# One-core transformer chain: the feed-forward transpose of the last layer moved by one step, with its tail reordered

## The diff under test

It moves y3 of tile i-4 to step i, behind the first score group and ahead of the mT transpose, and the ScalarE copy and the GpSimd mix with it; y3 and mT exchange places in bank 6. The copy waits for mT's transpose. The end of the loop and the tail of all four engines are reordered: rk of tile 5 and wo3 of tile 6 go between the two parts of pv3 of tile 7, the mixes of tiles 5 and 6 are GpSimd's (tile 6 was VectorE's), and tile 7's part 0 and tile 5's rk use their ordinary banks.

```diff
@@ -1645,7 +1645,7 @@
-    y3_psum, mT_psum = bank[6][:, P:2 * P], bank[6][:, 0:64].bitcast(BF16)
+    y3_psum, mT_psum = bank[6][:, 0:P], bank[6][:, P:P + 64].bitcast(BF16)
     rk3_psum, xT3_psum = bank[6][:, 0:2 * P], bank[6][:, 2 * P:3 * P]
     fv3_psum, q3_psum, wo3_at = bank[0][:, 0:P], bank[6][:, 0:P], bank[7][:, 2 * P:3 * P]
@@ -1653,23 +1653,23 @@
         return [0 <= t < TILES for t in ts]
+    def end1(i):
+        return (S["mt_psum"], i) if i - 1 < TILES else (S["y_psum"], 2 * TILES + i - 3)
+
     def end2(i):
         return (S["xt_psum"], 2 + 3 * TILES + i + 2) if i + 1 < TILES else (S["f3_rk"], i - 3)
-    def end3(i):
-        return (S["y_psum"], 2 * TILES + i - 2) if i >= 3 else (S["q_psum"], TILES + i + 2)
-
     def pe_free1(pe, i):
         pe.wait_ge(S["q_sb"], TILES + min(i + 1, TILES))
-        if i >= 4:
-            pe.wait_ge(S["y_sb"], 2 * TILES + i - 3)
     def pe_free2(pe, i):
         if i == 0:
             pe.wait_ge(S["q_sb"], TILES + 1)
         if 1 <= i <= TILES:
             pe.wait_ge(S["mt_sb"], i)
+        if i >= 4:
+            pe.wait_ge(S["y_sb"], 2 * TILES + i - 3)
     def pe_free3(pe, i):
         if i >= 4:
@@ -1701,8 +1701,6 @@
     def act_q3(act, t):
         act.wait_ge(S["q_psum"], TILES + t + 1)
-        if t >= 2:
-            act.wait_ge(*end3(t - 1))
         if t >= 3:
             act.wait_ge(S["sr_psum"], t - 2)
         act.activation(qT[:, t % 3, :], q3_psum, ACT.Identity, bias=bq_s[:, :], scale=SCALE[3]).then_inc(S["q_sb"], 1)
@@ -1745,9 +1743,6 @@
     LAST = TILES - 1
-    def pv3_at(t, part):
-        return bank[1][:, 0:C] if (t, part) == (LAST, 0) else bank[7][:, part * C:(part + 1) * C]
-
     def pe_pv3(pe, t, part):
         if part == 1:
             pe.wait_ge(S["ex3"], 3 * t + 3)
@@ -1755,13 +1750,9 @@
                 pe.wait_ge(S["xupd"], BASE3)
             else:
                 pe.wait_ge(S["o3"], t)
-            if t == LAST:
-                pe.wait_ge(S["xupd"], BASE3 + t)
         else:
             pe.wait_ge(S["xupd"], BASE3 + t)
-            if t == LAST:
-                pe.wait_ge(S["max3"], 3 * TILES)
-        o = pv3_at(t, part)
+        o = bank[7][:, part * C:(part + 1) * C]
         b = t // TPB
         for j in range(4):
             for r in range(4):
@@ -1780,11 +1771,11 @@
         dve.wait_ge(S["rc3"], t + 1)
         if t >= 2:
             dve.wait_ge(S["wo3_psum"], t - 1)
-        dve.tensor_tensor(oT[t % 2], pv3_at(t, 0), rden[t % 2], ALU.mult).then_inc(S["o3"], 1)
+        dve.tensor_tensor(oT[t % 2], bank[7][:, 0:C], rden[t % 2], ALU.mult).then_inc(S["o3"], 1)
     def pe_wo3(pe, t):
         pe.wait_ge(S["o3"], t + 1)
-        if t < LAST - 1:
+        if t < LAST:
             pe.wait_ge(S["rc3"], t + 2)
         pe.matmul(bank[5][:, 0:P] if t == LAST else wo3_at, oT[t % 2], w("wo3"), start=True, stop=True).then_inc(S["wo3_psum"], 1)
@@ -1811,7 +1802,10 @@
     def act_y3(act, t):
         b, i = divmod(t, TPB)
-        act.wait_ge(S["y_psum"], 2 * TILES + t + 1)
+        if t >= LAST - 1:
+            act.wait_ge(S["y_psum"], 2 * TILES + t + 1)
+        else:
+            act.wait_ge(*end1(t + 4))
         act.activation(YT[:, b, 1 + i * P:1 + (i + 1) * P], bank[2][:, 0:P] if t == LAST else y3_psum, ACT.Copy).then_inc(S["y_sb"], 1)
     mu2 = w128_sb[:, W128["muR"][0] + GROUP_SHIFT[3]:W128["muR"][0] + GROUP_SHIFT[3] + 2]
@@ -1834,16 +1828,15 @@
         b, i = divmod(t, TPB)
         dve.wait_ge(S["y_sb"], 2 * TILES + t + 1)
         dve.wait_ge(S["f3_rk"], t - 1)
-        dve.wait_ge(S["f3_b"], t)
         before, now = YT[:, b, i * P:(i + 1) * P], YT[:, b, 1 + i * P:1 + (i + 1) * P]
         dve.tensor_tensor(PC[:, t % 2, 0:C], now, before, ALU.subtract).then_inc(S["f3_a"], 1)
-        dve.wait_ge(S["f3_a"], t + 7)
+        dve.wait_ge(S["f3_a"], 2 * t + 1)
         for m in range(2):
             last = dve.scalar_tensor_tensor(ys[:, t % 2, m * C:(m + 1) * C], PC[:, t % 2, 0:C], mu2[:, m:m + 1], before, ALU.mult, ALU.add)
         last.then_inc(S["f3_b"], 1)
     def rk_psum(t):
-        return bank[3][:, 0:2 * P] if t == LAST else bank[4][:, 0:2 * P] if t == LAST - 2 else rk3_psum
+        return bank[3][:, 0:2 * P] if t == LAST else rk3_psum
     def pe_f3_rk(pe, t):
         pe.wait_ge(S["f3_b"], t + 1)
@@ -1851,7 +1844,7 @@
         pe.matmul(rk_psum(t)[:, C:2 * C], ys[:, t % 2, 0:C], w("wr"), start=True, stop=True).then_inc(S["f3_rk"], 1)
     def act_f3(act, t):
-        if t >= LAST - 2:
+        if t >= LAST - 1:
             act.wait_ge(S["f3_rk"], t + 1)
         else:
             act.wait_ge(*end2(t + 4))
@@ -1909,6 +1902,8 @@
             if s3:
                 pe_s3(pe, i, 0)
             pe_free1(pe, i)
+            if y:
+                pe_y3(pe, i - 4)
             if st:
                 pe_mt(pe, i - 1)
             if pv:
@@ -1933,35 +1928,41 @@
                 pe_f3_v(pe, i - 4)
             if after:
                 pe_q3(pe, i + 1)
-            if wo:
-                pe_y3(pe, i - 3)
-            if i == TILES:
-                pe_wo3(pe, 6)
             if st:
                 pe_sr(pe, i - 1)
-
-        pe_warm(pe, bank[1], 1)
+        i = TILES + 1
+        pe_free1(pe, i)
+        pe_y3(pe, 5)
+        pe_warm(pe, bank[1], 2)
         pe_pv3(pe, 7, 1)
+        pe_free2(pe, i)
+        pe_f3_rk(pe, 5)
+        pe_wo3(pe, 6)
         pe_pv3(pe, 7, 0)
+        pe_f3_v(pe, 5)
+        pe_warm(pe, bank[1], 2)
+        pe_free3(pe, i)
         pe_y3(pe, 6)
         pe_wo3(pe, 7)
-        pe_f3_rk(pe, 5)
-        pe_warm(pe, bank[7], 2)
-        pe_f3_v(pe, 5)
-        pe_warm(pe, bank[7], 2)
+        pe_warm(pe, bank[1], 5)
+        pe_free2(pe, i + 1)
+        pe_f3_rk(pe, 6)
+        pe_warm(pe, bank[1], 2)
         pe_y3(pe, 7)
-        pe_f3_rk(pe, 6)
-        pe_warm(pe, bank[7], 1)
+        pe_warm(pe, bank[1], 2)
+        pe_f3_v(pe, 6)
+        pe_warm(pe, bank[1], 2)
         pe_f3_rk(pe, 7)
-        pe_f3_v(pe, 6)
-        pe_warm(pe, bank[7], 2)
+        pe_warm(pe, bank[1], 2)
         pe_f3_v(pe, 7)
     def act_attention3(act):
         act.activation(table[:, :], half[:, :], ACT.Exp)
-        for i in range(1, TILES + 1):
-            _, st, _, wo, y = tiles(i, i - 1, i - 2, i - 3, i - 4)
+        for i in range(1, TILES + 2):
+            _, st, _, _, y = tiles(i, i - 1, i - 2, i - 3, i - 4)
             after = i + 1 < TILES
+            if y:
+                act_y3(act, i - 4)
             if st:
                 act_mt(act, i - 1)
             if y:
@@ -1974,16 +1975,12 @@
                 act_st(act, i - 1)
             if after:
                 act_q3(act, i + 1)
-            if wo:
-                act_y3(act, i - 3)
             if st:
                 act_sr(act, i - 1)
         act_y3(act, 6)
-        act_f3(act, 5)
-        act_f3_square(act, 5)
-        act_y3(act, 7)
         act_f3(act, 6)
         act_f3_square(act, 6)
+        act_y3(act, 7)
         act_f3(act, 7)
         act_f3_square(act, 7)
@@ -2012,19 +2009,17 @@
                 dve_nhl(dve, i)
             if pv:
                 dve_o3(dve, i - 2)
-            if i == TILES:
-                dve_xupd3(dve, 6)
-                dve_f_stats(dve, 3, 6)
             if y:
                 dve_f3_out(dve, i - 4)
+        dve_rden(dve, 7)
+        dve_xupd3(dve, 6)
+        dve_f_stats(dve, 3, 6)
+        dve_o3(dve, 7)
         dve_f3_apply(dve, 6)
-        dve_rden(dve, 7)
-        dve_o3(dve, 7)
+        dve_f3_out(dve, 5)
         dve_xupd3(dve, 7)
         dve_f_stats(dve, 3, 7)
-        dve_f3_mix(dve, 6)
         dve_f3_apply(dve, 7)
-        dve_f3_out(dve, 5)
         dve_f3_mix(dve, 7)
         dve_f3_out(dve, 6)
         dve_f3_out(dve, 7)
@@ -2032,18 +2027,19 @@
     def pool_attention3(pool):
         pool_ln(pool, ln_index(3, 2))
         for i in range(1, TILES + 1):
-            wo = 0 <= i - 3 < TILES
+            _, _, _, wo, y = tiles(i, i - 1, i - 2, i - 3, i - 4)
+            if y:
+                pool_f3_mix(pool, i - 4)
+            if i + 1 < TILES:
+                pool_xbias(pool, 3, i + 1)
             if wo:
                 pool_f_ln(pool, 3, i - 3)
                 pool_f3_apply(pool, i - 3)
             if i + 2 < TILES:
                 pool_ln(pool, ln_index(3, i + 2))
-            if i == TILES:
-                pool_f_ln(pool, 3, 6)
-            if wo:
-                pool_f3_mix(pool, i - 3)
-            if i + 1 < TILES:
-                pool_xbias(pool, 3, i + 1)
+        pool_f3_mix(pool, 5)
+        pool_f_ln(pool, 3, 6)
+        pool_f3_mix(pool, 6)
         pool_f_ln(pool, 3, 7)
     with nc.Block() as block:
```

## The program it belongs to

```python
def _L3_xattn_ref(x, context, w_q, b_q, w_k, b_k, w_v, b_v, w_o, b_o):
    ...
    scores = jnp.einsum('bqhd,bkhd->bhqk', q, k) * scale
    weights = jax.nn.softmax(scores, axis=-1)
    out = jnp.einsum('bhqk,bkhd->bqhd', weights, v).reshape(B, Lq, D)
    return out @ w_o + b_o
def _reference_tuple_inner(x, W_r, W_k, W_v, mu_r, mu_k):
    x_prev = jnp.concatenate([jnp.zeros((B, 1, C), x.dtype), x[:, :-1, :]], axis=1)
    xr = mu_r * x + (1.0 - mu_r) * x_prev
    xk = mu_k * x + (1.0 - mu_k) * x_prev
    r = jax.nn.sigmoid(jnp.einsum('btc,dc->btd', xr, W_r))
    k = jnp.einsum('btc,dc->btd', xk, W_k)
    k_act = jnp.square(jax.nn.relu(k))
    out = r * jnp.einsum('btc,dc->btd', k_act, W_v)
...
x = x + jnp.tanh(g_xattn[3]) * _L3_xattn_ref(_layernorm(x, axis=-1), ctx_768, ...)
x = x + jnp.tanh(g_ffn[3]) * _L3_ffn_ref(_layernorm(x, axis=-1), ...)
```

## Where the time went without the edit

| | |
|---|---|
| median of 3 runs | 484.27 us (484.01 to 484.32) |
| profiled execution | 484.01 us, span 482.2 us |
| PE busy | 463.7 us (96%) |
| DVE busy | 336.9 us (70%) |
| ACT busy | 261.4 us (54%) |
| POOL busy | 106.1 us (22%) |
| chain that ended last | PE 86%, DVE 7%, ACT 3%, issue 2%, DMA 1% |

### One profiled run, no edit

The page is one execution under the profiler, slowest core; times in us unless marked ns, Lnnn a source line. Parts: engine busy times, 40 slices in busy tenths (PEclk is TensorE's granted clock), DMA queues, the critical chain, the costliest instruction groups (busy, mean ns, idle before and its releaser), DMA issues.

```text
span 482.2 us, 10933 instructions
## 1 busy us (share of the span) xinstructions
PE 463.7 (96%) x3873; PEld 332.0 (69%) x3877; DVE 336.9 (70%) x934; ACT 261.4 (54%) x915; POOL 106.1 (22%) x228
## 2 busy tenths in 40 slices
PE   8999999999999999999999999997999998999986
PEld 4655688888888888887853334696886674666664
DVE  1465788888889888879765543577887557777745
ACT  3444778778777777776810122413875534344352
POOL 1000111111222422221020000116237221055342
PEclk9999999999999999999999999999999999999999
DMA  8910400000000000000443633150003130000000
GB/s 222 316 75 3 175 1 2 1 1 3 2 1 1 1 2 1 1 2 1 135 155 127 202 131 88 42 176 2 1 1 110 50 132 0 3 3 3 3 24 22
DMA packets 15029, 26.81 MB, mean 56 GB/s; under 512 B 2464, under 2 KB 5504, under 8 KB 14592
## 3 DMA queue, kind: packets, MB, share of 16 engines
q1 hardware_dynamic: 14576, 25.81, 16.9%
q10 hardware_dynamic: 400, 0.31, 0.3%
HBM read 25.45 MB, written 0.66 MB: 54 GB/s over the span
## 4 chain that ended last, share of the span: by engine, by line
PE 86%; DVE 7%; ACT 3%; issue 2%; DMA 1%; POOLq 0%; SPq 0%; ACTq 0%; POOL 0%; DVEq 0%
PE psum L598 14%; PE psum L668 12%; PE psum L1199 6%; PE psum L648 6%; PE psum L1624 4%; PE psum L1769 3%; PE psum L1202 3%; PE psum L1531 3%; PE psum L669 3%; PE psum L1518 3%; PE psum L286 2%; PE psum L1379 2%; PE psum L309 2%; PE psum L1719 2%; PE psum L289 2%
## 5 line engine op out<-in xcount | busy, mean ns | idle before, releaser
L623 ACT ACTIVATE E<-psum,nm 128x154 f32<-128x154 f32 x288 | 110.1, 394 | 46.8 <-DVE nm L613 24.3
L598 PE MATMUL psum<-G,xT 128*128 128x308 f32 x256 | 82.5, 428 | 0.0
L668 PE MATMUL psum<-VOM,PT 128*128 128x128 f32 x576 | 76.4, 275 | 0.5 <-DVE X L687 0.4
L668 PEld LDWEIGHTS psum<-VOM,PT 128*128 128x128 f32 x576 | 70.0, 192 | 1.0 <-DVE X L687 1.0
L623 ACT ACTIVATION_READ_ACCUMULATOR E<-psum,nm 128x1 f32 x288 | 60.2, 209 | 0.0
L655 ACT ACTIVATE PT<-psum 128x640 f32<-128x640 f32 x72 | 50.6, 703 | 2.3 <-PE psum L649 2.2
L635 DVE TENSOR_TENSOR NM<-E,rr 128x512 f32<-128x512 f32 x72 | 50.0, 694 | 2.5
L598 PEld LDWEIGHTS psum<-G,xT 128*128 128x128 f32 x256 | 41.8, 191 | 10.5 <-issue 5.8
L648 PEld LDWEIGHTS psum<-cf_sb,NM 128*128 128x128 f32 x288 | 33.9, 141 | 18.7 <-issue 8.9
L648 PE MATMUL psum<-cf_sb,NM 128*128 128x128 f32 x288 | 43.8, 275 | 3.1 <-ACT PT L655 1.7
L217 POOL TENSOR_SCALAR ve<-mv 128x1 f32<-128x1 f32 x40 | 8.8, 219 | 143.6 <-DVE mv L213 142.7
(11 more groups left out here) (276 smaller groups left out, 896.3 us busy)
## 6 DMA issues: line engine op xcount, KB each, us to landing
VOM<-r_rows SPq DMA_DIRECT2D x32, 256.0 KB, 3.4
VOM<-r_rows SPq DMA_DIRECT2D x58, 128.0 KB, 3.0
w_sb<-in_w SPq DMA_DIRECT2D x1, 2056.0 KB, 7.2
w_sb<-in_w SPq DMA_DIRECT2D x1, 1610.0 KB, 12.5
w_sb<-in_w SPq DMA_DIRECT2D x1, 1024.0 KB, 10.6
w_sb<-in_w SPq DMA_DIRECT2D x5, 192.0 KB, 7.2
w_sb<-in_w SPq DMA_DIRECT2D x3, 256.0 KB, 6.7
X<-in_x SPq DMA_DIRECT2D x1, 512.0 KB, 12.2
```

The costliest lines, as they stand in the source:

```text
L598: mm = pe.matmul(dst, lhs, G[l % 2][:, t // TPB, h:h + 2, :], start=True, stop=(l != 1))
L623: a = act.activation(E[:, u % 2, j, 0:KEYS], sview(u)[j // 2][:, (j % 2) * KEYS:(j % 2 + 1) * KEYS], ACT.Exp, bias=nm[:, u % 2, j:j + 1], ...
L668: pe.matmul(o, PT[:, u % 2, j, :], VOM[l % 2][:, t // TPB, 4 * g + j, :], start=(g == 0 and j == 0), stop=False)
```

## Measured

Slower: a run takes 0.91% more time than it did.

The changed kernel takes 488.64 us (median of 4, 488.46 to 490.53), beside 484.14 us for the kernel before: ratio 1.0091, interval 1.0076 to 1.0106, +4.50 us. The forecast was 488.3 us, in a range of 486.4 to 489.8.

What follows compares the result with a forecast made beforehand. The prediction took the layer to be bound by TensorE, with only waits in its order and the last tile's chain moving the end. 0.8 + 0.25 - 0.45 + 3.4 = 4.0 us gave 488.3 us, range 486.4 to 489.8.

Steps and rivals of the forecast that it cites:

- The loop step: Four loop steps: TensorE waits about 0.2 us for GpSimd's mix ahead of rk in each, 0.8 us in all.
- The fifth step: Step i = 8: copy behind the VOR exp, rk a microsecond late, but TensorE waited for a reciprocal anyway; 0.25 us.
- The gain before the last exp: Tail: y3(5) and wo3(6) leave the path before the last exp at 469.57, worth -0.45 us.
- Tile 7 behind tile 5's mix: Tail: rk(5) ahead of pv3(7,0) waits for a mix ending 472.5; o3(7) comes at 474.4, before at 472.68.
- Tile 7's variance behind tile 6's mix: Tail: GpSimd takes tile 7's variance only after mix(6), 476.0 to 477.9; 477.9 instead of 474.54, +3.4 us.
- its 3.4 us: Tail: the delay of tile 7's variance, from 474.54 to 477.9, with the rest of the last chain as before.
- The strongest way to another outcome: Loop and tail: mixes hide in their slack, tail keeps its 0.45 us gain, 483.8 us; within 0.2% 7%, faster 3%.

## Review

### Why the prediction was right

The kernel got slower mainly by the order in which its tail now runs. TensorE takes tile 5's rk, the matmul that needs GpSimd's mix, and tile 6's attention product ahead of tile 7's attention values; and GpSimd takes tile 6's mix ahead of tile 7's variance. So GpSimd's mix of three operations (1.9 us) stands twice on the path that sets the end, and to a lesser part it does so in every loop step. The loop's move alone gives 484.68 us (+0.83). With the loop's move kept and both orders of the tail undone the kernel takes 485.10 us (+1.27), and the whole change takes 488.64 us (+4.50). So over 3 us of the loss are the tail's order.

- **The loop step.** Forecast: the transpose of the feed-forward input is made one step later, its mix then ends 0.2 us after TensorE wants it, 0.8 us over four steps. Right in kind: TensorE waited 0.22 us for the mix in each, where it had not waited before, and the steps grew by 0.26, 0.26, 0.25 and 0.31 us, 1.08 by the trace.
- **The fifth step.** Forecast 0.25 us, because TensorE waits there for a reciprocal anyway. Measured by the trace: -0.03, from the transpose of the step's maxima (mT) to the scores behind it. The wait for the mix is 0.85 us long there and replaces the old one completely.
- **The gain before the last exp.** Forecast -0.45 us, as a transpose and a product leave TensorE's path ahead of the last scores. This term failed: from the mT transpose of step 8 to the last exp only 0.06 us was gained, 0.03 of it in the fifth step's stretch above. TensorE came sooner to the last score group and waited 0.39 us for the exp before it to free its banks. Time taken out of TensorE ahead of a wait for another engine is not gained. For this term and the one before the forecast had -0.20 us together and the trace -0.06: that their misses nearly cancel is luck.
- **Tile 7 behind tile 5's mix.** Forecast: tile 5's mix can only start after the last exp and the copy, ends 472.5, and as its matmul now stands ahead of tile 7's values, tile 7's attention output, at 472.68 before, comes at 474.4. The mix ended at 472.27 and its matmul ran at 472.40, but the output came at 475.12. The mix itself was not late, as it had started at 470.93 before and now started at 470.45; the order on TensorE put it on the path. What the forecast had missed is a wait for a PSUM bank: the values of tile 7 now go to the bank from which VectorE still reads tile 6's product, and TensorE stood 0.44 us until that had ended at 473.71. No run took this wait away by itself. With tile 7's values and output product put directly behind its row sums (and tile 6's product and VectorE's steps to suit), tile 7's statistics were ready 2.7 us sooner, and yet the kernel gained only 1.1 us (487.22).
- **Tile 7's variance behind tile 6's mix.** Forecast 477.9 us instead of 474.54, because GpSimd works in order; it was 478.40, while its statistics had been ready at 477.27. Right in kind, and 0.5 us too early, as tile 6's normalization on VectorE (475.33) stood behind the late output above. With this mix on VectorE, and tile 5's still in the way, the kernel takes 487.43 us (0.9 less).
- **How the two tail costs stand to each other.** The forecast summed the tail along one chain, which is why its 3.4 us nearly held (3.83 by the trace). They are not two independent costs: the wait in GpSimd's queue begins when tile 7's statistics are ready and ends when tile 6's mix is done. Bringing the statistics forward lengthens it from 1.1 to 2.7 us; taking the mix away alone uncovers the late statistics. Undone together they give 3.2 us, with 1.1 and 0.9 alone (3.15, 1.15 and 0.92 by the traces). That the order and not the work on GpSimd is the cost is shown by two kernels that both have tile 7's values early and TensorE's last steps ordered to suit: with tile 6's mix still on GpSimd but behind tile 7's variance 485.09 us, with it on VectorE 485.10 us. The queue turned by itself, in the changed kernel, was not run.

Cutting the mix to one of its three operations gave 486.17 us: 2.2 us of the 4.5 hang on its length. The strongest way to another outcome, that the mixes would hide in the slack that they had (1.25 us in the loop steps), is ruled out by TensorE's seven waits for the mix (3.6 us in all, none before).

### What to carry to other kernels

Before moving a step later, take the slack of everything behind it up to the engine that sets the time; here 1.25 us of slack met a copy and a mix started 1.4 us later. Time taken out of an engine just ahead of a wait for another engine counts for nothing: of 0.45 us expected from it here, 0.06 at most arrived. In a tail, order each queue by the last tile's chain: a short operation of the last tile belongs ahead of a long one of the tile before, as an engine that works in order makes the one wait for the inputs of the other as well. If undoing one cost gives less than its trace promises, look for the wait into which it turned, and undo both.

### What the runs showed that I had not expected

VectorE's tensor_tensor on two SBUF operands took 0.29 us in the kernel before, and 0.74 us where GpSimd's addition ran over it: in the timeline of the kernel that takes tile 7's variance first, it began at 477.45, inside GpSimd's operation of 477.40 to 478.04. The kernel before:

```profile
476.57 0.29 DVE L1839 TENSOR_TENSOR w_sb<-YT 128x128 f32<-128x128 f32 x1
```

In the same timeline VectorE's update of X, which also reads two SBUF operands, took 0.53 us at 476.94, inside a GpSimd operation of 476.71 to 477.32, and 0.35 us elsewhere. Both ended 0.15 us after GpSimd's operation did.

The Trainium skill ("SBUF — State Buffer", Who interferes with whom) says that a VectorE instruction with two SBUF inputs contends with a GpSimd instruction that reads SBUF, and that the ports they share are an exclusive lock. The trace agrees in kind: the instruction that came second was drawn out to just behind the end of the first. It was drawn out by 0.45 us, a little less than the 0.59 left of GpSimd's operation. No run here took this overlap away by itself.
